# Three transformer blocks on eight cores: double query and key stacks in tiles of 64 rows, and the rows of the maxima sent by GpSimd's queue

**Trace summary.** The page is one execution under the profiler, slowest core; times in us unless marked ns, Lnnn a source line. Parts: engine busy times, 40 slices in busy tenths (PEclk is TensorE's granted clock), DMA queues, the critical chain, the costliest instruction groups (busy, mean ns, idle before and its releaser), DMA issues.

```text
span 655.1 us, 12310 instructions; the slowest of 8 cores (650.4 to 655.1 us)
## 1 busy us (share of the span) xinstructions
PE 569.1 (87%) x4616; PEld 308.5 (47%) x4616; DVE 460.8 (70%) x1124; ACT 387.3 (59%) x717; POOL 139.6 (21%) x375
## 2 busy tenths in 40 slices
PE   1659869999999986879999999999998389999865
PEld 1535435665555554643332334444553245666544
DVE  7219949978886724798889989998831298685352
ACT  1424636687488592406876587667888055859521
POOL 3425413212122313112101000103041134221100
PEclk9668979999999997898999999999999599999976
DMA  8365620000000229322300000000032912200000
GB/s 159 118 101 103 118 31 3 3 3 2 3 1 2 51 31 141 74 30 49 50 2 2 3 2 1 3 3 2 2 71 32 125 27 39 39 3 2 11 0 9
DMA packets 37908, 23.72 MB, mean 36 GB/s; under 512 B 6760, under 2 KB 36696, under 8 KB 37720
## 3 DMA queue, kind: packets, MB, share of 16 engines
q1 hardware_dynamic: 37848, 22.92, 20.2%
HBM read 13.58 MB, written 8.91 MB: 34 GB/s over the span
## 4 chain that ended last, share of the span: by engine, by line
PE 68%; DVE 17%; DMA 4%; ACT 4%; POOL 3%; issue 2%; SPq 2%; POOLq 0%; DVEq 0%; ACTq 0%
PE PS L810 18%; PE PS L790 17%; PE PS L767 12%; DVE NM L1062 10%; PE PS L913 8%; PE PS L745 3%; PE PS L922 3%; DMA QS<-CTS 2%; DMA QS<-scratch_parts 2%; PE PS L833 2%; PE PS L770 1%; DVE KZ L1048 1%; DVE WS L1280 1%; PE PS L853 1%; SPq L1424 1%
## 5 line engine op out<-in xcount | busy, mean ns | idle before, releaser
L1062 DVE TENSOR_REDUCE NM<-PS 128x1 f32<-128x512 f32 (+1 forms) x544 | 313.1, 632 | 45.4 <-PE PS L770 28.8
L941 ACT ACTIVATE EXPS<-PS 128x512 f32<-128x512 f32 x496 | 267.9, 604 | 101.8 <-PE PS L790 98.9
L790 PE MATMUL PS<-QS,KZ 128*128 128x256 bf16 (+2 forms) x992 | 190.9, 276 | 11.1 <-DMA QS<-CTS 8.2
L767 PE MATMUL PS<-KZ,QS 128*128 128x512 bf16 (+1 forms) x544 | 181.6, 371 | 16.5 <-DMA QS<-scratch_parts 11.0
L810 PE MATMUL PS<-EXPS,V 128*32 128x256 f32 (+2 forms) x1984 | 156.2, 393 | 0.1
L790 PEld LDWEIGHTS PS<-QS,KZ 128*128 128x128 bf16 x992 | 77.6, 98 | 114.7 <-DVE NM L1062 29.3
L767 PEld LDWEIGHTS PS<-KZ,QS 128*128 128x128 bf16 x544 | 52.9, 100 | 71.0 <-DVE NM L1062 25.8
L913 PE MATMUL PS<-HID,W 128*128 128x256 f32 x228 | 64.0, 424 | 8.9 <-ACT HID L1026 4.8
L810 PEld LDWEIGHTS PS<-EXPS,V 128*32 128x32 f32 x1984 | 41.1, 109 | 53.7 <-issue 46.2
L1338 POOL CAST CT<-NM 128x8 bf16<-128x8 f32 (+2 forms) x44 | 8.4, 192 | 216.7 <-DVE NM L1073 117.1
L913 PEld LDWEIGHTS PS<-HID,W 128*128 128x128 f32 x228 | 44.5, 208 | 21.5 <-issue 4.9
(11 more groups left out here) (116 smaller groups left out, 478.9 us busy)
## 6 DMA issues: line engine op xcount, KB each, us to landing
KZ<-scratch_parts SPq DMA_DIRECT2D x16, 192.0 KB, 4.6
scratch_parts<-PARTS SPq DMA_DIRECT2D x30, 96.0 KB, 2.3
QS<-scratch_parts SPq DMA_DIRECT2D x14, 192.0 KB, 5.9
scratch_parts<-PARTS SPq DMA_DIRECT2D x36, 64.0 KB, 2.1
W<-weights SPq DMA_DIRECT2D x1, 2050.0 KB, 14.4
QS<-query_rows SPq DMA_DIRECT2D x6, 256.0 KB, 9.0
KZ<-scratch_parts SPq DMA_DIRECT2D x4, 384.0 KB, 8.6
scratch_parts<-PARTS SPq DMA_DIRECT2D x6, 192.0 KB, 3.0
```

The costliest lines, as they stand in the source:

```text
L767: last = pe.matmul(to[:, 0:hi - lo], QS[:, h // 2, a * P:(a + 1) * P], KZ[:, h % 2, h // 2, lo:hi], start=True, stop=not tail)
L790: last = pe.matmul(to[:, k * n * P:(k + 1) * n * P], KZ[:, h % 2, h // 2, kt * P:(kt + 1) * P], QS[:, h // 2, lo * P:(lo + n) * P], start= ...
L941: act.activation(exps(l, u, g, kt)[:, j:j + many, :], ring_bank(s, many * n).rearrange("p (j n) -> p j n", j=many), ACT.Exp).then_inc(sm[" ...
L1062: dve.tensor_reduce(NM[:, i % 2, (lo - k0 * P) // BANK, a - a0, j:j + 1], ring_bank(s, hi - lo), AXX, ALU.max, negate=True).then_inc(sm["v ...
```

**Old kernel.**

- median of 3 runs: 656.81 us (656.28 to 658.74)
- the profiled execution: 656.85 us, span of its slowest core 655.1 us
- spans of the eight cores: 650.4 to 655.1 us, granted clock 0.928 to 0.942
- PE busy: 569.1 us (87%), 4616 matmuls
- DVE busy: 460.8 us (70%)
- ACT busy: 387.3 us (59%)
- POOL busy: 139.6 us (21%)
- chain that ended last: PE 68%, DVE 17%, DMA 4%
- L1062, row maxima on DVE: 544, 313.1 us
- L941, exponentials on ACT: 496, 267.9 us
- L790, score matmuls on PE: 992, 190.9 us
- L767, maximum matmuls on PE: 544, 181.6 us
- L770, mask matmuls on PE: 192, 42.4 us

**Computes.**

```python
def attention(q, k, v):                 # 16 heads, HD = 8
    s = einsum('bhqd,bhkd->bhqk', q, k) * HD ** -0.5
    s = where(causal, s, -inf)          # blocks 0 and 2
    s = s + slopes * rel                # block 1
    return einsum('bhqk,bhkd->bhqd', softmax(s), v)

x = x + 0.5 * ffn_block(layernorm(x))   # block 0: attention, then experts
x = x + attn_block(layernorm(x))        # block 1
x = x + 0.5 * ffn_block(layernorm(x))   # block 2
```

**Patch.** Keys are stored compactly in KS, and a head group of four lies wholly on one half of the partitions: even groups on rows 0 to 63, odd groups on rows 64 to 127. Maximum and score matmuls contract 64 rows. QS and KS each exist twice and are used by layer parity, so the stack of layer l waits for the scores of layer l - 2. The mask of the diagonal tile becomes two matmuls of 64 rows. The rows of the negated maxima go out as one transfer from GpSimd's queue instead of two from SyncE's. The zero fill of KZ is gone; the scheduler models the two halves as free separately, and the hidden tiles of the experts shrink to make room.

```diff
-ROWS = [(4 * g + 2 * q + e, d) for e in range(2) for d in range(HD) for g in range(G) for q in range(2)]
+def half(g):
+    return g % 2
+def places(g):
+    return slice(g // 2 * 4, g // 2 * 4 + 4)
+ROWS_HEADS = np.array([4 * (2 * q + e) + j for e in range(2) for q in range(G // 2) for j in range(4)])
+ROWS = [(h, d) for e in range(2) for d in range(HD) for h in ROWS_HEADS[e * H // 2:(e + 1) * H // 2]]
...
-LOADS = [..., "heads", "keys0", "keys1", "rows0", "rows1", "w_late"]
+LOADS = [..., "heads", "keys00", "keys01", "rows00", "rows01", "w_late", "keys10", "keys11", "rows10", "rows11"]
...
+def halves(name):
+    return half(name[3]) if name[0] in ("max", "score") else None
...
+            if e == "t":
+                top = max(can, key=way.get)
+                if halves(top[1]) is None or half_free[halves(top[1])] > now + 1e-9:
+                    can = [op for op in can if all(half_free[h] <= now + 1e-9 for h in ((0, 1) if halves(op[1]) is None
+                                                                                      else (halves(op[1]),)))]
+                    if halves(top[1]) is None and top not in can or not can:
+                        continue
...
+            if e == "t":
+                for h in ((0, 1) if halves(op[1]) is None else (halves(op[1]),)):
+                    half_free[h] = free_at[e]
+                running.append((free_at[e], None))
+                free_at[e] = free_at[e] if halves(op[1]) is None else now + PE_ISSUE
...
-        negmask = sb("negmask", [P, P], BF16)
+        rowsel = sb("rowsel", [P, 2, P], BF16)
+        negrows = sb("negrows", [P, 2, P], BF16)
...
-        QS = sb("QS", [P, H // 2, S], BF16)
-        KZ = sb("KZ", [P, 2, H // 2, S], BF16)
+        QS = sb("QS", [P, 2, H // 2, S], BF16)
+        KS = sb("KS", [P, 2, H // 2, S], BF16)
...
-        HID = sb("HID", [P, 12, BANK], FP32)
+        HID = sb("HID", [P, 12, MOST * P], FP32)
...
-                        last = pe.matmul(to[:, 0:hi - lo], QS[:, h // 2, a * P:(a + 1) * P], KZ[:, h % 2, h // 2, lo:hi],
-                                         start=True, stop=not tail)
-                        if tail:
-                            last = pe.matmul(to[:, at - lo:at - lo + P], identb[:, :], negmask[:, :], start=False, stop=True)
+                        last = pe.matmul(to[:, 0:hi - lo], QS[rows_of(g), l % 2, place(g, j), a * P:(a + 1) * P],
+                                         KS[rows_of(g), l % 2, place(g, j), lo:hi], start=True, stop=not tail)
+                        for k in range(2 * tail):
+                            last = pe.matmul(to[:, at - lo:at - lo + P], rowsel[rows_of(g), k, :], negrows[rows_of(g), k, :],
+                                             start=False, stop=(k == 1))
...
-                            last = pe.matmul(to[:, k * n * P:(k + 1) * n * P], KZ[:, h % 2, h // 2, kt * P:(kt + 1) * P],
-                                             QS[:, h // 2, lo * P:(lo + n) * P], start=True, stop=True)
+                            last = pe.matmul(to[:, k * n * P:(k + 1) * n * P],
+                                             KS[rows_of(g), l % 2, place(g, j + k), kt * P:(kt + 1) * P],
+                                             QS[rows_of(g), l % 2, place(g, j + k), lo * P:(lo + n) * P], start=True, stop=True)
...
-                        dve.memset(KZ[HROWS * (1 - e):HROWS * (2 - e), e, :, :].bitcast(I32), 0).then_inc(sm["v_zero"], 1)
...
+                    elif s[0] == "turn":                    # on GpSimd
+                        _, l, u, g = s
+                        i, (a0, na, _, _, part) = NTH_UNIT[l, u, g], UNITS[l][u]
+                        pool_waits.wait_ge("v_ring", sm, nth["v", s])
+                        if part == 1:
+                            pool_waits.wait_ge("t_scores", sm, latest("t", last_scores(l, u - 1, g)))
+                        rows = len(max_rows(l, u)) * NC_ROWS
+                        at = HROWS * half(g) + EXTRA + MAX_ROWS[max_rows(l, u)[0]]
+                        pool.dma_start(QS[at:at + rows, l % 2, places(g), a0 * P:(a0 + na) * P],
+                                     CTS[0:4 * rows, i % 2, 0:na * P]).then_inc(sm[f"d_max{i % 2}"], 16)
...
-                        if l:
-                            sp.wait_ge(sm["t_scores"], latest("t", last_scores(l - 1, len(UNITS[l - 1]) - 1, G - 1)))
+                        if l >= 2:
+                            sp.wait_ge(sm["t_scores"], latest("t", last_scores(l - 2, len(UNITS[l - 2]) - 1, G - 1)))
...
-                    elif s[0] == "turn":                    # on SyncE
-                        for e in range(2):
-                            at = HROWS * e + EXTRA + MAX_ROWS[max_rows(l, u)[0]]
-                            sp.dma_start(QS[at:at + rows, 2 * g:2 * g + 2, a0 * P:(a0 + na) * P],
-                                         CTS[e:4 * rows:2, i % 2, 0:na * P]).then_inc(sm[f"d_max{i % 2}"], 16)
```

More of the change, by code:

```diff
@@ L57 @@
 MASK_ROW = ALIBI_ROW + 6
+def half(g):
[4 more added lines that the diff above has]
+ROWS = [(h, d) for e in range(2) for d in range(HD) for h in ROWS_HEADS[e * H // 2:(e + 1) * H // 2]]
+ROW_FEATURE = np.array([h * HD + d for h, d in ROWS])
+ROW_HEAD = np.array([h for h, _ in ROWS])
 def f32_parts(v):
@@ L101, in additive_rows @@
                 query[2, MASK_ROW + i, :, i * P:(i + 1) * P] = 1.0
-    return key, query
-ROWS = [(4 * g + 2 * q + e, d) for e in range(2) for d in range(HD) for g in range(G) for q in range(2)]
-ROW_FEATURE = np.array([h * HD + d for h, d in ROWS])
-ROW_HEAD = np.array([h for h, _ in ROWS])
-ROWS_HEADS = np.array([4 * g + 2 * q + e for e in range(2) for g in range(G) for q in range(2)])
+    return key, query[:, :, ROWS_HEADS, :]
 def columns(parts):
@@ L138 @@
 OUT_CHUNKS = [(l, c) for l in range(LAYERS) for c in range(len(DONE[l]))]
+MOST = max(DONE[l][c][1] for l, c in EXPERT_CHUNKS)
 PREP_CHUNKS = [(l, c) for l in range(LAYERS) for c in range(len(PREP[l]))]
@@ L248 @@
 LEVEL_UPS = (UPS1, UPS2, UPS3)
-LOADS = ["x0", "vectors", "w_early"] + [f"x{c}" for c in range(1, len(PREP[0]))] + ["heads", "keys0", "keys1", "rows0",
-         "rows1", "w_late"]
+LOADS = ["x0", "vectors", "w_early"] + [f"x{c}" for c in range(1, len(PREP[0]))] + ["heads", "keys00", "keys01", "rows00",
+         "rows01", "w_late", "keys10", "keys11", "rows10", "rows11"]
 URGENCY = {'m_up': 5.2,
@@ L276 @@
            'p_norm': 7.9,
-           'zero': -21.2,
            'p_spread': -4.9,
@@ L295 @@
 LANDING = {("load", "x0"): 5.0, ("load", "x1"): 5.0, ("load", "x2"): 9.0, ("load", "w_early"): 7.0, ("load", "heads"): 7.0,
-           ("load", "keys0"): 11.0, ("load", "keys1"): 11.0, ("load", "rows0"): 11.0, ("load", "rows1"): 11.0,
-           ("load", "w_late"): 17.0, ("p_store",): 2.4, ("stack",): 4.0}
+           ("load", "keys00"): 7.0, ("load", "keys01"): 7.0, ("load", "rows00"): 7.0, ("load", "rows01"): 7.0,
+           ("load", "w_late"): 15.0, ("load", "keys10"): 12.0, ("load", "keys11"): 12.0, ("load", "rows10"): 12.0,
+           ("load", "rows11"): 12.0, ("p_store",): 2.4, ("stack",): 4.0}
 ISSUE_US = 0.6
 SIGNAL = 0.2
+PE_ISSUE = 0.02
 RING_KINDS = ("max", "score", "turn", "out", "p_turn", "p_qk", "p_v", "p_sum", "p_spread", "m_aturn", "m_ao", "m_out",
@@ L324, in all_steps @@
     step(("ones",), ("v", 0.8, []))
-    for e in range(2):
-        step(("zero", e), ("v", 4.3, []))
     step(("w_early",), ("v", 0.4, [("d", ("load", n)) for n in ("vectors", "w_early")]))
@@ L341, in all_steps @@
             ps = {("d", ("stack", l, c)) for c in chunks_over(l, (position(l, a), 1)) + chunks_over(l, (lo // P, n // P))}
-            ps = sorted(ps) + [("v", ("zero", e)) for e in range(2)] + [("d", ("load", f"{k}{e}")) for e in range(2) for k in ("keys", "rows")]
+            ps = sorted(ps) + [("d", ("load", f"{k}{l % 2}{e}")) for e in range(2) for k in ("keys", "rows")]
             if part == 1:
-                ps.append(("d", ("turn", l, u - 1, g)))
+                ps.append(("g", ("turn", l, u - 1, g)))
             tail = is_ffn(l) and hi == (position(l, a) // 2 + 1) * 2 * P
@@ L352, in all_steps @@
         step(("turn", l, u, g), ("t", 0.06 * na, [("g", split)]),
-             ("v", 0.07 + 0.07 * na, [("d", ("turn",) + two)] if two else []),
-             ("d", ISSUE_US * 2, back))
+             ("v", 0.07 + 0.07 * na, [("g", ("turn",) + two)] if two else []),
+             ("g", ISSUE_US, back))
         for kt, lo, n in pieces(l, u):
@@ L358, in all_steps @@
             for s in score_steps(l, u, g, kt):
-                step(s, ("t", 0.015 + s[6] * max(w, 64) / 2400, [("d", ("turn", l, u, g)), score_chain]),
+                step(s, ("t", 0.015 + s[6] * max(w, 64) / 2400, [("g", ("turn", l, u, g)), score_chain]),
                      ("s", 0.06 + s[6] * w / 1180, [("t", ("values",) + old)] if old else []))
@@ L416, in all_steps @@
             step(("p_store", l, c, w), ("d", ISSUE_US * 6, [("g", ("p_split", l, c, w, 3))]))
```

(91 more changed lines are left out.)

**Predicted.** The prediction took TensorE as the limit where the change acts. From 656.8 us it subtracted 28 (overlap), 11 (stacks), 5 (queue) and 3 (start) and added 2 (GpSimd's issue), giving 612 us, range 585 to 643 us.

**Outcome.** Run time went up by 5.6%.

The changed kernel takes 694.46 us, median of 4 runs (692.93 to 697.0), against 657.77 us before, with a ratio of 1.056 (95% interval 1.051 to 1.061). It is slower by 5.6%.

What follows compares the result with a forecast made beforehand.

Steps and rivals of the forecast that it cites:

- TensorE bounds the saturated stage: From 370 to 480 us TensorE was taken as the limit, busy for 110.00 of 110 us.
- its 106 us for the score matmuls: Whole-run TensorE streaming time reckoned for score matmuls, about 106 us, with as much again for the maximum matmuls.
- The halves overlap, worth some 60 us of TensorE and 28 us at the end: Next group's maxima stream alongside present scores: some 60 us of TensorE, 28 us on the end after masks, VectorE and ScalarE.
- the prediction's share of 60%: Portion of the 106 us of streaming that was expected to overlap between the two halves, some 60 us.
- the 50 us counted as net gain: TensorE time expected to be saved by overlap, some 60 us less 10 us for more mask matmuls.
- Split mask, 10 us of TensorE: 192 more mask matmuls, estimated at 0.055 us each, were to cost TensorE 10 us.
- Double stacks, 11 us: At the layer transition, second stacks end the wait for the previous layer's last scores, saving 11 us.
- GpSimd's queue, 5 us gained, 2 us lost: Rows of the maxima no longer queue behind the stack's transfers, saving 5 us; GpSimd's slower issue costs some 2 us.
- start, 3 us: At the kernel's start, dropping the two zero fills of 3.47 us was to save 3 us.
- The other side: Rival: no overlap, mask adds 10 us, late GpSimd transfers 26 us, transitions win back 19 us: 674 us; chance of slower 0.07.

**Why the prediction was wrong.**

The forecast was 612 us, and the kernel takes 694.5 us. The direction was wrong.

**The main cause: 64-row matmuls lower the granted TensorE clock, and the slowest core loses more by it than the overlap brings.** With the order of work untouched and only the contraction put back to 128 rows, the kernel took 671.7 us in place of 694.5, and the cores' granted clock rose from between 0.873 and 0.908 to between 0.951 and 0.961. With the order that the scheduler makes for a serial TensorE, the same exchange took it from 744.9 us (0.809 to 0.858) to 653.5 us (0.939 to 0.956), within 0.5% of the kernel before, 656.6 us in those runs. Both exchanges also put constant weights in place of the data. That this isn't the cause is shown by three kernels with the same constant tile, the same order and the same columns: 653.5 us with 128 rows, 701.1 us with 72 and 818.7 us with 64.

| median, us | serial order | order for two halves |
|---|---|---|
| 128 rows | 653.5 | 671.7 |
| 64-row tiles | 744.9 | 694.5 |

**TensorE bounds the saturated stage.** Right for the kernel before. Its 110 us of 110 was a count at the full clock, and the prediction took that clock as given. It also put 1,024 columns at 0.44 us; the starts that it read, 420.15 and 420.58 us, give 0.43 us, and its 106 us for the score matmuls, and as much for the maxima, go with that.

**The halves overlap, worth some 60 us of TensorE and 28 us at the end.** That they overlap was right: matmuls of the two halves start 0.01 us apart. The size was less, an estimated 47 us by the starts of core 0; the prediction's share of 60% had no row behind it. The Trainium skill, TensorEngine Tiling (Array Packing), Key Properties, says that different tiles load and multiply in parallel; the trace agrees, at 120.93 and 120.94 us. The step that failed is the price: "I count 28 us on the end" reckons at an unchanged clock, and the loss of clock that the 64-row matmuls bring is in no term of the sum. The time at 1.2 GHz, half the full clock, is twice the missing share of the span: 2 x 0.127 x 691.6 = 176 us on the slowest core. Between the cores of the changed kernel the span rises by 0.39 us for each microsecond of it (a line through the eight cores, from 123 us at 1.2 GHz with a span of 669 us to 176 us with 692 us). The kernels with the constant tile in the serial order give a like figure: from 128 to 64 rows the mean of the cores goes from 73 to 355 us at 1.2 GHz and from 648 to 780 us of span, 0.47 us for each. Drawn out to the 58 us or so of the kernel with 128 rows in the same order, far outside the points that it goes through, the first line gives an estimate of 644 us, 22 us under the 666 us that the cores of that kernel take on average. By this estimate the overlap is worth not much less than the 28 us forecast, and the 118 us more at 1.2 GHz take back 46 us on the slowest core. With 0.47 us in place of 0.39 the two are 27 and 55 us.

The Trainium skill, TensorE: Matmul & The Clock Gate, The HAM clock gate, says that the clock is set by how busy the engine has been. The busy share of the profile can't stand for that here: in the same 80 us of the run the serial order counted 75.0 us busy with 128 rows and 75.8 us with 64-row tiles, at 0.98 and 0.54 of the clock. The measurement decides: rows at work matter too. With 72 rows, no other tile shape and the same order, the time went from 653.5 to 701.1 us; with 64 rows that never overlap, to 818.7 us. Of this last step the pauses at 174 further changes of shape are an estimated 16 us themselves, at 0.09 us each; whether they also lower the clock, or the tile itself does, stays open.

**Left out: changes of tile shape.** Before, scores, maxima and expert matmuls used the whole array, and the products with the values, in tiles of 32 columns, had another shape; so had the small transposes of the negated maxima, 12 or 24 columns wide, into which the same pause leads. Counted by the starts of the matmuls on a core, that makes 500 changes. Now there are 708. The timeline of the kernel before shows the price of one:

```profile
420.36 0.38 PE L767 MATMUL PS<-KZ,QS 128*128 128x512 bf16 x1
...
420.58 0.38 PE L790 MATMUL PS<-QS,KZ 128*128 128x256 bf16 x2
...
420.80 0.38 PE L767 MATMUL PS<-KZ,QS 128*128 128x512 bf16 x1
...
421.11 0.64 PE L810 MATMUL PS<-EXPS,V 128*32 128x256 f32 x8
```

A 512-column matmul is followed after 0.31 us by another shape (420.80 to 421.11), where the next of its own shape comes after 0.22 us (420.36 to 420.58): 0.09 us a change, so 208 more are an estimated 19 us of TensorE, over a third of the 50 us counted as net gain. The 64-row tiles show the same: in the changed kernel 256 columns are followed after 0.199 us by another shape and after 0.109 us by their own. The Trainium skill, TensorEngine Tiling (Array Packing), Key Properties, says that a change of mode drains the engine; the trace agrees, by these 0.09 us. That many of them lie on the path isn't shown.

**Left out: the order itself.** A scheduler that lets a matmul free the engine after 0.02 us places all other work anew. With 128 rows this order costs 18.2 us (671.7 against 653.5). With tiles it earns 50 us (694.5 against 744.9): the overlap is an estimated 47 us of columns in place of 20, and the slowest core is at 1.2 GHz for 176 us in place of 283; the two weren't separated. One place of the cost is visible with 128 rows on core 2: the stack of the last chunk of layer 1 went out at 324.6 us in this order and at 308.7 us in the serial one (310.7 us before, 329.6 us in the changed kernel).

**Split mask, 10 us of TensorE.** About right: the mask matmuls were busy for 42.4 us before and for 52.9 us in the kernel with 128 rows and serial order. In the changed kernel it is 56.1 us, at its lower clock.

**Double stacks, 11 us.** Not found in the changed kernel. The wait for the last scores is gone, but the first stores of the last layer come at 499.6 us in place of 483.4, and a transfer of 12.39 us still stands in the chain. The prediction counted a transfer as saved when only its permission to start came earlier. With 128 rows and serial order part of it is there: on core 2 the stores begin at 487.8 us, and the transfer that before was issued at 506.5 us goes out at 500.9 us, 5.6 us earlier.

**GpSimd's queue, 5 us gained, 2 us lost; start, 3 us.** The matmuls waited 7.4 us for these rows, before 8.2 us, so almost nothing was won. The slower issue by GpSimd wasn't isolated: with these transfers back on SyncE's queue the changed kernel took 708.5 us, 688.1 to 717.2 over five runs, too wide a scatter to tell. VectorE's first maxima begin at 45.5 to 47.5 us on cores 2 and 0 in place of 49.9, about as forecast. Double stacks, queue and start together, in the kernel with 128 rows and serial order, gave 3 us (653.5 against 656.6), in place of 17; the further mask matmuls are in those 3 us too.

**The other side.** Slower by halves that don't overlap and late transfers, 674 us, was the strongest rival named. It had the right sign by luck: the halves did overlap, and TensorE's wait for the transfers didn't grow.

**What to carry to other kernels.**

Splitting the array into row tiles lets matmuls overlap, but here the granted clock fell when fewer rows of the array worked: take the clock from a run, core by core, before counting the columns as won. A core that fell to 1.2 GHz for 44 us here ended 22 us after the fastest, and the slowest one sets the time. And a dependency removed brings nothing when the scheduler then does the work ahead of it later.

**What the runs showed of the hardware.**

- A 512-column matmul with 72 of 128 rows of input advances the engine by 0.216 us at the full clock, as with 128 rows, and yet the kernel was 47.6 us slower by the medians, and the clock 0.883 to 0.915 against 0.939 to 0.956.
- With 64 rows and no overlap, a core spent 80 us at 1.2 GHz while the profile counted TensorE busy for 80.00 of 80 us.
- With 64 rows the cores part widely: the same kernel took 719.6 us on one core (clock 0.843) and 816.2 us on another (0.734).
- A change of tile shape holds TensorE up by 0.09 us at the full clock: 0.309 against 0.216 us after 512 columns. Matmuls with 12 or 24 output columns count with the 32-column tiles in this, and those with 72 rows with the whole array.
